# The chosen-experts stage with split operands: three fp32r products for each f32 product

**Profiler page.** How to read it: one execution, slowest core, us unless ns; L and a number is a source line. 1 busy time by engine, 2 the same in 40 slices (tenths; PEclk the granted TensorE clock), 3 DMA queues, 4 the chain that set the end, 5 groups by cost and what they waited for, 6 DMA issues and landing times. The chain is left out here.

```text
span 3413.7 us, 62807 instructions
## 1 busy us (share of the span) xinstructions
PE 2894.4 (85%) x20071; PEld 2352.8 (69%) x20071; DVE 2002.1 (59%) x4263; ACT 1689.1 (49%) x3898; POOL 1123.7 (33%) x1053
## 2 busy tenths in 40 slices
PE   5999999663299999489999999997768968887998
PEld 3999998552166666377878787886357726766887
DVE  2565564565633333367676676765288648855776
ACT  3666665431022222166666666675467546743332
POOL 2111111102133333245454544431077517730110
PEclk8999999885599999799999999999889989997999
DMA  1111110001266666321111111110000000000001
GB/s 51 31 34 34 31 34 23 14 2 40 73 199 200 198 200 197 139 65 53 58 56 56 57 54 57 54 50 15 19 1 1 1 0 1 1 1 24 23 23 34
DMA packets 114918, 187.88 MB, mean 55 GB/s; under 512 B 21282, under 2 KB 75876, under 8 KB 114164
## 3 DMA queue, kind: packets, MB, share of 16 engines
q1 hardware_dynamic: 95458, 129.27, 12.0%
q0 software_dynamic: 15360, 48.25, 5.1%
q10 hardware_dynamic: 3986, 8.83, 0.7%
HBM read 147.53 MB, written 38.70 MB: 55 GB/s over the span
## 5 line engine op out<-in xcount | busy, mean ns | idle before, releaser
L2605 POOL TENSOR_TENSOR mamba_scan_inp<-mamba_dtu,mamba_scan_b_all 128x512 f32<-128x512 f32 x256 | 319.8, 1273 | 104.2 <-ACT mamba_scan_b_all L2622 50.9
L2730 DVE TENSOR_TENSOR_SCAN mamba_scan_h<-mamba_scan_dec,mamba_scan_inp 128x512 f32<-128x512 f32 x256 | 298.2, 1207 | 29.0 <-ACT mamba_scan_dec L2629 26.1
L711 POOL DMA_INDIRECT chosen_rows<-table,top_slots x192 | 181.7, 946 | 284.2 <-DVE chosen_y L821 243.0
L1838 PE MATMUL cross_ps_s<-cross_kv_t,cross_q_keys 128*128 128x290 f32 x1536 | 254.3, 307 | 21.1 <-ACT cross_kv_t L2020 15.5
L1838 PEld LDWEIGHTS cross_ps_s<-cross_kv_t,cross_q_keys 128*128 128x128 f32 x1536 | 222.6, 191 | 53.0 <-issue 22.1
L2044 ACT ACTIVATE cross_probs<-cross_ps_s,cross_row 128x289 f32<-128x289 f32 x256 | 128.4, 502 | 189.8 <-DVE cross_row L2239 189.6
L1872 PE MATMUL cross_ps_z<-cross_probs_t,cross_kv 128*128 128x512 f32 x768 | 220.9, 410 | 1.1
L2629 ACT ACTIVATE mamba_scan_dec<-mamba_dt,mamba_decay 128x496 f32<-128x496 f32 x256 | 173.3, 679 | 82.0 <-DVE mamba_scan_h L2730 81.9
L361 PE MATMUL moe_experts_pair<-moe_experts_x,moe_experts_wgu 128*128 128x512 f32 x816 | 199.5, 394 | 15.5 <-POOL moe_experts_wd L337 15.5
L1317 POOL TENSOR_TENSOR cross_in_q_own<-cross_Q,cross_in_own 128x512 f32<-128x512 f32 x64 | 67.1, 1049 | 433.1 <-DVE cross_in_q L1512 433.1
L821 DVE TENSOR_SCALAR chosen_y<-chosen_ps_y,chosen_rows 128x256 f32<-128x256 f32 x192 | 81.1, 477 | 208.8 <-PE chosen_ps_y L751 208.8
(11 more groups left out here) (331 smaller groups left out, 7035.6 us busy)
## 6 DMA issues: line engine op xcount, KB each, us to landing
chosen_wgu<-in_L_ffn_up SPq DMA_DIRECT2D x64, 384.0 KB, 3.7
y_rows<-chosen_y SPq DMA_DIRECT2D x64, 384.0 KB, 2.4
cross_in_ctx_t<-in_ctx_t SPq DMA_DIRECT2D x64, 257.0 KB, 2.7
cross_raw<-in_ctx SPq DMA_DIRECT2D x64, 256.0 KB, 2.8
cross_kv_tail<-tail_parts SPq DMA_DIRECT2D x64, 99.0 KB
chosen_wd<-in_L_ffn_down SPq DMA_DIRECT2D x64, 96.0 KB
tail_parts<-cross_latent_parts SPq DMA_DIRECT2D x48, 128.0 KB
moe_experts_wgu<-in_L_ffn_up SPq DMA_DIRECT2D x17, 256.0 KB, 2.6
```

What stands on the lines that cost most here:

```text
L711: nc.gpsimd.indirect_dma_start(rows[e % 4][:, r, :], None, table[:, :], bass.IndirectOffsetOnAxis(ap=slots[:, e, r:r + 1], axis=0)).then_i ...
L1838: last = nc.tensor.matmul(ps_s[:, g % 2, 0:COLS], q_keys[a][:, c, s4, g * P:(g + 1) * P], kv_t[s2][b][:, c, :], start=(c == 0 and a + b == 0),
L2605: nc.gpsimd.tensor_tensor(inp[c][:, :], dtu[:, c, q * NQ:(q + 1) * NQ], b_all[s][:, :], ALU.mult).then_inc(fed, 1)
L2730: v.tensor_tensor_scan(h[s][c][:, :], dec[c % 2][:, :], inp[c][:, :], 0.0, ALU.mult, ALU.add).then_inc(scanned, 1)
```

**Starting point.**

| what | value |
| --- | --- |
| median of 3 executions | 3416.25 us (3412.93 to 3418.78) |
| profiled execution, its own time | 3415.43 us |
| its span in the profile | 3413.7 us |
| mean granted TensorE clock | 0.927 |
| busy: TensorE / weight loads / VectorE / ScalarE / GpSimd | 85% / 69% / 59% / 49% / 33% |
| down product L751, mean of one record | 386 ns, 768 records |
| scaling of the result L821, mean of one | 477 ns, 192 of them |
| copy of the transposed rows L785, mean of one | 482 ns, 128 of them |

**Task.**

```python
def _L0_ffn_ref(hidden_states, gate_w, w_gate, w_up, w_down):
    ...
    scores = jax.nn.softmax(logits, axis=-1)
    topk_w, topk_ids = jax.lax.top_k(scores, TOP_K)
    topk_w = topk_w / (topk_w.sum(axis=-1, keepdims=True) + 1e-20)
    ...
    g = jax.lax.ragged_dot(sorted_tokens, jnp.swapaxes(w_gate, 1, 2), group_sizes)
    u = jax.lax.ragged_dot(sorted_tokens, jnp.swapaxes(w_up, 1, 2), group_sizes)
    h = jax.nn.silu(g) * u
    out = jax.lax.ragged_dot(h, jnp.swapaxes(w_down, 1, 2), group_sizes)
    ...
    y = (unsorted.reshape(B * S, TOP_K, D) * topk_w[..., None]).sum(axis=1)
```

**Patch.** Every operand of the stage's products is kept as two fp32r parts: high, a copy rounded to fp32r, and low, the value less its high part. Each f32 product becomes three fp32r products, high by high, low by high and high by low, summed in PSUM. ScalarE makes the high parts of the rows (the copy it made before), of the gate and up weights, of the down weights and of the gated product; VectorE makes the low parts of the rows, the down weights and the gated product; GpSimd makes the low parts of the gate and up weights, packed with the edge columns side by side. The `w_edge` copy goes. TensorE's order becomes edge(e), gate(e), down(e-1), transposes(e+1), up(e). Gathers are asked for one turn later in GpSimd's list, behind the subtraction for the next expert's weights.

```diff
+    PRODUCTS = ((0, 0), (1, 0), (0, 1))
...
             def _(pool):
...
+                def low(e):
+                    parts = wgu_parts[e % 2]
+                    pool.wait_ge(wgu_high, e * 2 + 1)
+                    nc.gpsimd.tensor_tensor(packed_edge(parts[1]), edge_of(wgu[e % 4]), packed_edge(parts[0]), ALU.subtract).then_inc(wgu_low, 1)
+                    pool.wait_ge(wgu_high, e * 2 + 2)
+                    nc.gpsimd.tensor_tensor(packed_main(parts[1]), main_of(wgu[e % 4]), packed_main(parts[0]), ALU.subtract).then_inc(wgu_low, 1)
...
+                low(0)
                 for e in range(E0):
-                    if e + 4 < E0:
-                        pool.wait_ge(y_scaled, e + 1)
+                    if e + 1 < E0:
+                        low(e + 1)
+                    if e >= 1 and e + 3 < E0:
+                        pool.wait_ge(y_scaled, e)
                         pool.sem_inc(issued, 1)
-                        gather(e + 4)
+                        gather(e + 3)
...
             def _(pe):
...
-                def product(to, weights, e, s, done):
-                    for c in range(KT):
-                        last = nc.tensor.matmul(to[:, 0:N], weights(c), x_t[s % 2][:, c, :], start=(c == 0), stop=(c == KT - 1))
+                def product(to, weights, s, done):
+                    for a, b in PRODUCTS:
+                        for c in range(KT):
+                            last = nc.tensor.matmul(to[:, 0:N], weights(a, c), x_t[s % 2][b][:, c, :],
+                                                    start=(c == 0 and a + b == 0), stop=(c == KT - 1 and b == 1))
                     last.then_inc(done, 1)
...
                 def step(e, i, s):
-                    pe.wait_ge(gu_loaded[s], i * 16 + 16)
-                    pe.wait_ge(x_copied, e * KT + KT)
+                    parts = wgu_parts[s % 2]
+                    pe.wait_ge(wgu_low, e * 2 + 1)
+                    pe.wait_ge(x_low, e * KT + KT)
+                    if at_least(e, 1):
+                        pe.wait_ge(edge_hidden, e)
+                    product(ps_e, lambda a, c: parts[a][:, c, 2 * P:2 * FF], s, edge_made)
                     if at_least(e, 1):
                         pe.wait_ge(main_gated, e)
-                    product(ps_g, lambda c: wgu[s][:, c, 0:P], e, s, gate_made)
+                    pe.wait_ge(wgu_low, e * 2 + 2)
+                    product(ps_g, lambda a, c: parts[a][:, c, 0:P], s, gate_made)
                     if at_least(e, 1):
                         down(e - 1, i - (1 if s == 0 else 0), (s - 1) % 4)
-                        pe.wait_ge(main_hidden, e)
-                    product(ps_u, lambda c: wgu[s][:, c, FF:FF + P], e, s, up_made)
                     if not is_last(e):
                         turn_x(e + 1, i + (s + 1) // 4, (s + 1) % 4)
-                    pe.wait_ge(packed, e + 1)
                     if at_least(e, 1):
-                        pe.wait_ge(edge_hidden, e)
-                    product(ps_e, lambda c: w_edge[s % 2][:, c, :, :].rearrange("p a f -> p (a f)"), e, s, edge_made)
+                        pe.wait_ge(main_hidden, e)
+                    product(ps_u, lambda a, c: parts[a][:, c, P:2 * P], s, up_made)
...
             def _(act):
...
                 def step(e, i, s):
+                    act.wait_ge(edge_made, e + 1)
+                    if at_least(e, 1):
+                        act.wait_ge(edge_hidden, e)
+                    nc.scalar.activation(gated[P - EDGE:P, 1, :], ps_e[0:EDGE, 0:N], ACT.Silu).then_inc(edge_gated, 1)
+                    if not is_last(e):
+                        up_high(e + 1, i + (s + 1) // 4, (s + 1) % 4)
                     act.wait_ge(gate_made, e + 1)
                     if at_least(e, 1):
                         act.wait_ge(main_hidden, e)
                     nc.scalar.activation(gated[:, 0, :], ps_g[:, 0:N], ACT.Silu).then_inc(main_gated, 1)
-                    if not is_last(e):
-                        pack(e + 1, i + (s + 1) // 4, (s + 1) % 4)
+                    act.wait_ge(edge_hidden, e + 1)
+                    if at_least(e, 2):
+                        act.wait_ge(y_made, e - 1)
+                    nc.scalar.copy(hidden_parts[s % 2][0][P - EDGE:P, 1, :], hidden[P - EDGE:P, 1, :]).then_inc(edge_high, 1)
+                    down_high(e, i, s)
                     if not is_last(e):
                         take_x(e + 1, s + 1)
-                    act.wait_ge(edge_made, e + 1)
-                    if at_least(e, 1):
-                        act.wait_ge(edge_hidden, e)
-                    nc.scalar.activation(gated[P - EDGE:P, 1, :], ps_e[0:EDGE, 0:N], ACT.Silu).then_inc(edge_gated, 1)
+                    act.wait_ge(main_hidden, e + 1)
+                    nc.scalar.copy(hidden_parts[s % 2][0][:, 0, :], hidden[:, 0, :]).then_inc(main_high, 1)
...
             def _(dve):
...
+                def take_low(e, s):
+                    for c in range(KT):
+                        dve.wait_ge(x_copied, e * KT + (c + 1))
+                        nc.vector.tensor_tensor(x_t[s % 2][1][:, c, :], ps_x[:, c, 0:N], x_t[s % 2][0][:, c, :], ALU.subtract
+                                                ).then_inc(x_low, 1)
...
                 def step(e, i, s):
+                    dve.wait_ge(edge_gated, e + 1)
+                    if at_least(e, 1):
+                        dve.wait_ge(edge_low, e)
+                    nc.vector.tensor_tensor(hidden[P - EDGE:P, 1, :], gated[P - EDGE:P, 1, :], ps_e[P - EDGE:P, 0:N],
+                                            ALU.mult).then_inc(edge_hidden, 1)
+                    dve.wait_ge(edge_high, e + 1)
+                    nc.vector.tensor_tensor(hidden_parts[s % 2][1][P - EDGE:P, 1, :], hidden[P - EDGE:P, 1, :],
+                                            hidden_parts[s % 2][0][P - EDGE:P, 1, :], ALU.subtract).then_inc(edge_low, 1)
+                    dve.wait_ge(wd_high, e + 1)
+                    nc.vector.tensor_tensor(wd_parts[s % 2][1][:, :, :], wd[s][:, :, :], wd_parts[s % 2][0][:, :, :], ALU.subtract
+                                            ).then_inc(wd_low, 1)
                     if at_least(e, 1):
                         scale(e - 1, i - (1 if s == 0 else 0), (s - 1) % 4)
+                    if not is_last(e):
+                        take_low(e + 1, s + 1)
                     dve.wait_ge(main_gated, e + 1)
                     dve.wait_ge(up_made, e + 1)
-                    nc.vector.tensor_tensor(hidden[s % 2][:, 0, :], gated[:, 0, :], ps_u[:, 0:N], ALU.mult).then_inc(main_hidden, 1)
-                    dve.wait_ge(edge_gated, e + 1)
-                    nc.vector.tensor_tensor(hidden[s % 2][P - EDGE:P, 1, :], gated[P - EDGE:P, 1, :], ps_e[P - EDGE:P, 0:N],
-                                            ALU.mult).then_inc(edge_hidden, 1)
+                    if at_least(e, 1):
+                        dve.wait_ge(main_low, e)
+                    nc.vector.tensor_tensor(hidden[:, 0, :], gated[:, 0, :], ps_u[:, 0:N], ALU.mult).then_inc(main_hidden, 1)
+                    dve.wait_ge(main_high, e + 1)
+                    nc.vector.tensor_tensor(hidden_parts[s % 2][1][:, 0, :], hidden[:, 0, :], hidden_parts[s % 2][0][:, 0, :],
+                                            ALU.subtract).then_inc(main_low, 1)
```

More of the change, by code:

```diff
@@ L634, in chosen_experts @@
     EDGE = FF - P
+    PRODUCTS = ((0, 0), (1, 0), (0, 1))
     with Space(nc, "chosen") as sp:
         wgu = [sp.sb(f"wgu{s}", [P, KT, 2 * FF]) for s in range(4)]
-        w_edge = [sp.sb(f"w_edge{s}", [P, KT, 2, EDGE]) for s in range(2)]
+        wgu_parts = [[sp.sb(f"wgu{s}_{a}", [P, KT, 2 * FF], F32R) for a in range(2)] for s in range(2)]
+        wd_parts = [[sp.sb(f"wd{s}_{a}", [P, 2, D], F32R) for a in range(2)] for s in range(2)]
+        hidden_parts = [[sp.sb(f"hidden{s}_{a}", [P, 2, N], F32R) for a in range(2)] for s in range(2)]
         wd = [sp.sb(f"wd{s}", [P, 2, D]) for s in range(4)]
         rows = [sp.sb(f"rows{s}", [P, SLOT_TILES, ROW]) for s in range(4)]
-        x_t = [sp.sb(f"x_t{s}", [P, KT, N]) for s in range(2)]
+        x_t = [[sp.sb(f"x_t{s}_{a}", [P, KT, N], F32R) for a in range(2)] for s in range(2)]
         gated = sp.sb("gated", [P, 2, N])
-        hidden = [sp.sb(f"hidden{s}", [P, 2, N]) for s in range(2)]
+        hidden = sp.sb("hidden", [P, 2, N])
         y = [sp.sb(f"y{s}", [P, SLOT_TILES, D]) for s in range(4)]
@@ L652, in chosen_experts, with main_of, edge_of, packed_main @@
         y_stored = [sp.sem(f"y_stored{s}") for s in range(4)]
[L653 to L656, removed]
+        names = ("zeroed", "x_turned", "x_copied", "x_low", "wgu_high", "wgu_low", "wd_high", "wd_low", "gate_made", "up_made",
+                 "edge_made", "main_gated", "edge_gated", "main_hidden", "edge_hidden", "main_high", "edge_high", "main_low",
+                 "edge_low", "y_made", "y_scaled", "y_acc", "issued")
```

(82 more changed lines are left out.)

**Estimate beforehand.** The path from edge product through down product, scalings and row subtractions was to bound an expert at 7.1 us, against 7.43 us. Saving 0.33 us on each of 64 experts (21 us), less 2 us fill, gave 3397 us, range 3365 to 3424 us.

**After the run.** Run time went up by 3.2%.

The changed kernel takes 3522.14 us (median, 3518.89 to 3528.54) beside 3414.84 us for the kernel before in the same comparison: a ratio of 1.0318, 95% interval 1.0301 to 1.0335. The profiled span went from 3413.7 to 3520.8 us.

A forecast was written before the change was run, and what follows sets the result against it.

The forecast's parts named there:

- GpSimd's gathers and two subtractions stay below that: Per expert in the mixture-of-experts stage: GpSimd's gathers and two weight subtractions need less than the 7.1 us turn.
- ScalarE's path: Edge SiLU, two weight copies, gate SiLU, two more copies: releases the down subtraction at about 4.0 us, ends at 7.1 us.
- the fill: Start of the stage, before the steady turns: a longer first fill costs some 2 us.
- VectorE's row subtractions: Low part of the next expert's rows: two subtractions of 384 columns take about 1.1 us.
- TensorE's own work: Per expert, fp32r products 3.1 us and 2.3 us, transposes near 0.95 us: TensorE alone would need 6.3 us.
- Its wait ahead of the edge product: The up product ends early and TensorE waits about 0.8 us per expert for the rows' low part.
- the loop through products, scaling and row subtractions: From the edge product's start through products, three scalings, two row subtractions and hand-offs: 7.1 us per expert.
- The route to a slower kernel that was named: ScalarE's copies and VectorE's subtractions run without overlap between neighbours: loop 7.6 us, 3427 us; slower given 0.19.

**Why the prediction was wrong.**

The forecast was 3397 us, slightly faster, and the kernel became 3522 us, 3.2% slower.

**The main cause.** The change gives VectorE subtractions with both operands in SBUF and gives GpSimd subtractions of its own, and the forecast left out what these do to each other. Three of VectorE's subtractions matter here: the edge subtraction (low part of the last 64 columns of the gated product), the down subtraction (low part of the down weights) and the row subtractions (low part of the next expert's rows). The edge subtraction starts while GpSimd makes its two weight subtractions in 63 of 64 cases, and then it ends 0.41 to 0.43 us after GpSimd, however early it started. It takes 1.8 us on average in place of 0.56 us. GpSimd's gathers in their turn wait for VectorE's scaling, which stands behind that subtraction, so the two engines make a closed loop: gathers 3.78 us, GpSimd's subtractions 2.02 us, the rest of the edge subtraction 0.42 us, down subtraction and scaling 2.02 us, 0.81 us until the next gather starts, together 9.05 us; an expert takes 9.06 us, where it took 7.43 us before the change. With one added wait, which lets GpSimd subtract only after VectorE's down subtraction, the edge subtraction was back at 0.56 us, the turn at 7.37 us and the kernel at 3416.92 us. That one wait takes back 105 us of the 107.

The Trainium skill, in "SBUF — State Buffer", section "SBUF: two separate sides", says that VectorE and GpSimd share one pair of SBUF ports under an exclusive lock, also when a VectorE instruction has two SBUF inputs and GpSimd reads SBUF. The traces agree: 63 caught edge subtractions ended 0.41 to 0.43 us after GpSimd, and with one input moved to PSUM the same subtraction took 0.56 us beside a running GpSimd while the wait moved to the next subtraction with two SBUF inputs (1.84 us where it was caught, 0.69 us where it was not).

The trace of the kernel before already had this collision, in the state-space block. A VectorE subtraction with both operands in SBUF took 1.23 us by itself, and 3.25 us when it started while GpSimd's addition of two SBUF operands ran:

```profile
2473.67 1.23 DVE L2541 TENSOR_TENSOR mamba_in_xc<-mamba_in_e,mamba_in_xc 128x1024 f32<-128x1024 f32 x1
...
2474.97 2.73 POOL L2464 TENSOR_TENSOR mamba_in_xc<-mamba_dt,mamba_in_xc 128x1024 f32<-128x1024 f32 x1 [16.24 <-DVE mamba_in_xc L2541]
...
2475.53 3.25 DVE L2541 TENSOR_TENSOR mamba_in_xc<-mamba_in_e,mamba_in_xc 128x1024 f32<-128x1024 f32 x1
```

The last mixture of experts, from which the forecast took its prices, does not show it: there VectorE's subtraction overlaps GpSimd's only where it starts first, 0.57 us ahead, and it keeps its 0.69 us.

**Step by step.**

- "GpSimd's gathers and two subtractions stay below that": this step failed. As a sum of work it holds (3.78 + 2.02 = 5.8 us per turn, below 7.1 us). What GpSimd's subtractions do to VectorE, and that its gathers wait for VectorE, was put at nothing. Asking for the gathers one turn later, with the collision left in place, cut the loop: the turn was 7.77 us and the kernel took 3443.86 us. So the wait of the gathers makes 78 us of the loss, and the bare collision, 0.45 us per expert or about 28 us in all, nearly all of the rest. Of the 125 us between forecast and measurement, this step is 105 us; ScalarE's path (64 x 0.27 = 17 us) and the fill, both below, are the rest.
- VectorE's row subtractions were put at about 1.1 us for two and took 1.01 us. A subtraction that was not caught took 0.55 to 0.56 us for 384 columns, with one operand in PSUM or with none, and 0.69 us for 512.
- TensorE's own work was sized well in sum: 6.3 us forecast, 6.2 us measured at full clock (edge and gate products 2.19 us, down product 2.15 us, transposes 0.57 us where 0.95 us was put, up product 1.30 us). Its wait ahead of the edge product was put at 0.8 us; in the steady turns of the changed kernel it was mostly 2.8 us, and about 1.3 us where the half-speed clock had stretched its own work, since the rows' low parts stood at the end of the delayed list.
- ScalarE's path, put at 7.1 us with the down subtraction released at about 4.0 us: undersized. With GpSimd's subtractions held, the turn is 7.37 us, because ScalarE's six instructions end 4.37 us after the edge product's start, and scaling and row subtractions queue behind the down subtraction. With that subtraction moved behind the main product, and GpSimd's held only until the edge subtraction was done, the turn was 6.9 to 7.0 us and the kernel took 3389.73 us (ratio 0.9924), so the loop through products, scaling and row subtractions, forecast at 7.1 us, was right within 0.2 us.
- The longer fill was put at 2 us. From the first gather to the last scaling, the 63 turns left out, the stage took 23.1 us before, 28.6 us in the changed kernel and 27.2 us with GpSimd's subtractions held: fill and end cost 4 to 6 us more.
- The route to a slower kernel that was named, ScalarE and VectorE without overlap between neighbours (7.6 us a turn, 3427 us), was not the one taken: the loop ran through VectorE and GpSimd, 9.06 us a turn.

**What to carry to other kernels.**

Before moving elementwise work that reads SBUF to GpSimd, mark VectorE's instructions that read two SBUF operands, and place GpSimd's work beside those that read PSUM; busy shares do not show the collision, but an instruction whose mean is three times that of its equals does. Then look for a wait that goes the other way: a collision of 0.45 us per turn became a loss of 1.7 us per turn because GpSimd's gathers waited for the engine that GpSimd had delayed. A wait that puts two engines out of step can be worth more than the start it delays.

**What the hardware showed beyond that.**

- A waiting VectorE subtraction was passed over. In one turn of the changed kernel the edge subtraction began 0.11 us after GpSimd's first subtraction, and GpSimd's second one, which began 0.59 us later still, went first as well. The edge subtraction lasted through both, 2.31 us.
- A gather issued by GpSimd took 0.95 us on average before the change; in the changed kernel the second gather of a turn, which starts while VectorE subtracts the main product's two SBUF operands, took 1.24 us. An overlap by itself need not do that: in the run that moved VectorE's down subtraction behind the main product, the first gather overlapped that subtraction, also of two SBUF operands, from about 0.5 us after its own start and took 0.97 us. No run tests the cause.
- TensorE's granted clock was 1.00 in the steady part of this stage before the change. In the changed kernel, with waits of up to 2.8 us ahead of the edge product, it fell to half speed (1.2 GHz) for a few us in about every third turn: a mean of 0.90 in the stretch below, and 1.00 again with GpSimd's subtractions held (waits of 1.15 us). In a half-speed turn the edge subtraction started later, waited less (about 1.05 us in place of 2.3 us) and ended with GpSimd all the same, so most of these turns took 9.06 us too. Three took 9.58 to 9.73 us, those in which the half speed lasted longest; together they cost about 2 us. A stretch of 100 us of the changed kernel (start:end, length, busy us and instructions of TensorE, weight loads, VectorE, ScalarE and GpSimd, granted clock, DMA share, GB/s):

```profile
1050.00:1150.00 100.00, 77.28 (x462) 73.71 (x462) 68.05 (x111) 47.90 (x99) 56.72 (x55) 0.90 0.52 162
```

What decides in which turn the clock falls was not tried.
